# Conditional graph attention on one core: scores of batch pairs on sixteen tiles, attends on eight 64x32 tiles, a second adjacency buffer

## The diff under test

- `scores` takes two batches at once and places their blocks on all sixteen 32x32 tiles; before, eight tiles were in use. It waits until the scores before have all been turned.
- `attend` uses 64x32 tiles: each of eight head pairs has two matmuls of 64 rows and 32 columns; before, one matmul of 128 rows and 64 columns ran over a block with zeros. Half of its output goes to a bank of the ring, half to bank 7, and `add_heads` adds them in two instructions. Values are double-buffered.
- The adjacency has two buffers, one per half group, loaded a group ahead.
- The prologue: the self weights are loaded and split by output block instead of by input chunk, twelve matmuls on ones run ahead, seven banks go round, VectorE evicts the first 20 tokens' features, ScalarE rounds them, and GpSimd subtracts.

```diff
-        adj_sb = sb("adj_sb", [P, NB * M, L], I32)
+        adj_a = sb("adj_a", [P, NB * M, L], I32)
...
-        spare = sb("spare", [P, 2 * F])
-        v_bd = sb("v_bd", [P, GB, HP, 2 * DH])
+        adj_b = sb("adj_b", [P, 2 * F], I32)
+        adj_sb = [adj_a[:], adj_b[:, 0:NB * M * L].rearrange("p (a l) -> p a l", l=L)]
+        v_bd = [sb(f"v_bd{k}", [P, GB, HP, DH]) for k in range(2)]
...
-        aff = [psum[:, 3:5, :], psum[:, 5:7, :]]
+        aff = [psum[:, 0:2, :], psum[:, 2:4, :]]
...
-        MAIN = [("sum", 0, 0)]
-        for g in range(G):
-            ahead = 2 if g > 0 else 0
-            MAIN += [("self", g, o) for o in range(FC)] + [("query", g, o) for o in range(ahead)]
-            MAIN += [("sum", g + 1, 0)] * (g + 1 < G) + [("query", g, o) for o in range(ahead, HP * (1 + (g == G - 1)))]
+        RING = (6, 4, 5)
+        MAIN = [("sum", 0, 0)] + [("self", 0, o) for o in range(FC)] + [("sum", 1, 0)] + [("query", 0, o) for o in range(HP)]
+        for g in range(G - 2):
+            n = g + 1
+            MAIN += [("self", n, o) for o in range(FC)] + [("heads", g, 0), ("query", n, 0), ("query", n, 1), ("sum", n + 1, 0),
+                                                           ("query", n, 2), ("query", n, 3), ("heads", g, 1), ("query", n, 4),
+                                                           ("query", n, 5), ("heads", g, 2), ("query", n, 6), ("query", n, 7),
+                                                           ("heads", g, 3)]
+        MAIN += [("self", G - 1, o) for o in range(FC)] + [("heads", G - 2, 0)] + [("query", G - 1, o) for o in range(4)]
+        MAIN += [("heads", G - 2, 1)] + [("query", G - 1, o) for o in range(4, 10)] + [("heads", G - 2, 2)]
+        MAIN += [("query", G - 1, o) for o in range(10, 12)] + [("heads", G - 2, 3)]
+        MAIN += [("query", G - 1, o) for o in range(12, 16)] + [("heads", G - 1, b) for b in range(GB)]
+
+        def flip(hp, b):
+            return 2 * (hp // 2 % 2) + b % 2
+
+        def head_slot(hp):
+            return hp // 2 % 2 * (HP // 2) + hp // 4 * 2 + hp % 2
...
         def main_bank(u):
-            return bank[MAIN.index(u) % 3]
+            return bank[RING[MAIN.index(u) % 3]]
 
         def main_freed(u):
             kind, g, o = u
             if kind == "sum":
                 return onehot_done, g + 1
+            if kind == "heads":
+                return sf_added, g * GB + o + 1
...
             def load_adj(g, k):
-                if g * 2 + k > 0:
-                    sp.wait_ge(adj_step, (g * 2 + k - 1) * 5 + 3)
-                sp.dma_start(adj_sb[:].rearrange("p a l -> p (a l)"), adj[g, k]).then_inc(adj_full, 16)
+                if g > 0:
+                    sp.wait_ge(adj_step, ((g - 1) * 2 + k) * 5 + 3)
+                elif k == 1:
+                    sp.wait_ge(key_mm, NKEY)
+                sp.dma_start(adj_sb[k].rearrange("p a l -> p (a l)"), adj[g, k]).then_inc(adj_full[k], 16)
...
+            load_weight(WV)
             for c in range(FC):
                 sp.dma_start(xk_raw[:, c, 0:KH], xkT[0, :, c, :]).then_inc(xk_full[c], 16)
-                load_weight(WV + c)
+            for o in range(1, FC):
+                load_weight(WV + o)
...
-            kv_main(0, 0, first_ready)
-            kv_main(0, 1)
-            kv_main(0, 2)
+
+            def second_half(c):
+                pe.wait_ge(xk_split2, c + 1)
+
+            pe.wait_ge(ones_ready, 1)
+            for _ in range(WARM):
+                nc.tensor.matmul(bank[7][:, 0:P], ones[:], ones[:], start=True, stop=True)
+            for o in range(FC):
+                pe.wait_ge(w_split, split_index(WV) + o + 1)
+                kv_main(0, o, first_half if o == 0 else None)
             kv_sums(0)
...
-                elif g == G - 1 and b == GB // 2:
+                elif g == G - 1:
                     pe.wait_ge(q_kept, (g + 2) * HP)
-                if i >= 2:
-                    pe.wait_ge(s_done, i - 1)
+                if i > 0:
+                    pe.wait_ge(s_done, i)
                 else:
                     pe.wait_ge(val_kept, NVAL)
-                for hp in range(HP):
-                    cols = slice(hp // 2 * N, (hp // 2 + 1) * N)
-                    for j in range(4):
-                        to = (j ^ (hp % 2 * 2)) * MP
-                        mm = nc.tensor.matmul(aff[b % 2][to:to + M, hp % 2, cols], kT[j * MP:(j + 1) * MP, hp, i * M:(i + 1) * M],
-                                              qT[j * MP:(j + 1) * MP, hp, b * N:(b + 1) * N], start=True, stop=True)
-                mm.then_inc(aff_done, 1)
+                for r in range(4):
+                    for f in range(2):
+                        hp = r // 2 * 4 + f * 2 + r % 2
+                        cols = slice(r * N, (r + 1) * N)
+                        for k in range(2):
+                            for j in range(4):
+                                to = (j ^ flip(hp, b + k)) * MP
+                                mm = nc.tensor.matmul(
+                                    aff[k][to:to + M, f, cols], kT[j * MP:(j + 1) * MP, hp, (i + k) * M:(i + k + 1) * M],
+                                    qT[j * MP:(j + 1) * MP, hp, (b + k) * N:(b + k + 1) * N], start=True, stop=True)
+                mm.then_inc(aff_done, 2)
 
             def attend(g, b):
                 i = g * GB + b
+                own = fresh(("heads", g, b))
                 pe.wait_ge(wt_done, i + 1)
                 if b == 0:
-                    pe.wait_ge(v_full, (g + 1) * 16 * 8)
+                    pe.wait_ge(v_full[g % 2], (g // 2 + 1) * 16 * 4)
                     if g == 0:
                         pe.wait_ge(bout_full, 16 * 8)
                 if i > 0:
                     pe.wait_ge(sf_added, i)
                 for hp in range(HP):
-                    rows = slice(hp % 2 * 2 * DH, (hp % 2 + 1) * 2 * DH)
-                    mm = nc.tensor.matmul(out_ps[rows, hp // 2 * N:(hp // 2 + 1) * N], v_bd[:, b, hp, :],
-                                          wT[i % 2][:, hp % 2 * (HP // 2) + hp // 2, :], start=True, stop=True)
+                    f = hp // 2 % 2
+                    for e in range(2):
+                        rows, to = slice((e ^ f) * 2 * MP, ((e ^ f) + 1) * 2 * MP), (hp % 2 * 2 + e) * DH
+                        mm = nc.tensor.matmul((out_ps if f else own)[to:to + DH, hp // 4 * N:(hp // 4 + 1) * N],
+                                              v_bd[g % 2][rows, b, hp, :], wT[i % 2][rows, head_slot(hp), :],
+                                              start=True, stop=True)
                 mm.then_inc(pv_done, 1)
...
                 scores(g, 0)
                 self_features(n, 0)
                 self_features(n, 1)
-                scores(g, 1)
                 self_features(n, 2)
                 self_features(n, 3)
                 scores(g, 2)
-                scores(g, 3)
                 attend(g, 0)
...
-            def kv_out(u):
+            def kv_round(u):
                 h, o = divmod(u, FC)
                 toks = slice(h * KH, (h + 1) * KH)
-                act.wait_ge(kv_mm, u + 1)
-                ps = bank[early_bank(u)][:, 0:KH]
-                nc.scalar.activation(sf_kv[:, o, toks], ps, ACT.Identity, bias=bself_c[:, o:o + 1]).then_inc(kv_kept, 1)
-                nc.scalar.activation(kv_hi[:, o, toks], ps, ACT.Identity, bias=bself_c[:, o:o + 1]).then_inc(kv_rounded, 1)
+                act.wait_ge(kv_kept, u + 1)
+                nc.scalar.activation(kv_hi[:, o, toks], sf_kv[:, o, toks], ACT.Copy).then_inc(kv_rounded, 1)
...
-            def kv_low(u):
+            def kv_keep(u):
                 h, o = divmod(u, FC)
                 toks = slice(h * KH, (h + 1) * KH)
-                dve.wait_ge(kv_rounded, u + 1)
-                dve.wait_ge(kv_kept, u + 1)
-                nc.vector.tensor_tensor(kv_lo[:, o, toks], sf_kv[:, o, toks], kv_hi[:, o, toks].bitcast(F32),
-                                        ALU.subtract).then_inc(kv_split, 1)
+                dve.wait_ge(kv_mm, u + 1)
+                nc.vector.tensor_scalar(sf_kv[:, o, toks], bank[early_bank(u)][:, 0:KH], bself_c[:, o:o + 1], None, ALU.add
+                                        ).then_inc(kv_kept, 1)
 
             def edge_count(g, k):
                 i = g * 2 + k
-                dve.wait_ge(adj_full, (i + 1) * 16)
-                nc.vector.tensor_reduce(count[:], adj_sb[:], AX_X, ALU.add).then_inc(adj_step, 1)
+                dve.wait_ge(adj_full[k], (g + 1) * 16)
+                nc.vector.tensor_reduce(count[:], adj_sb[k], AX_X, ALU.add).then_inc(adj_step, 1)
...
             def add_heads(g, b):
                 i = g * GB + b
                 dve.wait_ge(pv_done, i + 1)
-                own = sf[g % 2][:, :, b, :]
-                nc.vector.tensor_tensor(own, out_ps.rearrange("p (c n) -> p c n", c=FC), own, ALU.add).then_inc(sf_added, 1)
+                own = sf[g % 2][:, :, b, :].rearrange("p (c q) n -> p q c n", q=2)
```

(166 more changed lines are left out.)

59 lines of the change are left out of this document (31 added, 28 removed).

## The program it belongs to

```python
def forward(v, q, adj, W_self, b_self, w_bias, b_bias, Wq, bq, Wk, bk, Wout, bout):   # 16 heads of 32, 20 keys
    q_exp = where(v.sum(-1) == 0, 0, q[:, None, :])
    self_feat = concat([v, q_exp], -1) @ W_self.T + b_self
    output = self_feat
    for d in range(2):                       # the adjacency, and its transpose
        A = (adj if d == 0 else swapaxes(adj, 1, 2))[:, :, :20, :]
        cond, vb = A.sum(-1), A @ w_bias + b_bias
        kv = self_feat[:, :20]
        qh, kh = heads(self_feat @ Wq[d].T + bq[d]), heads(kv @ Wk[d].T + bk[d])
        aff = einsum('bnhd,bmhd->bnhm', qh, kh) / sqrt(32)
        w = softmax(where(cond > 0, aff, -9e15) + vb)
        output += einsum('bnhm,bmf,hgf->bnhg', w, kv, Wout[d]) + bout[d]
    return v + relu(output)
```

## The kernel as it stood

| | before |
|---|---|
| time, median of 3 runs | 450.83 us (450.67 to 453.25) |
| profiled execution: its own time / its span | 452.71 / 450.4 us |
| TensorE matmul busy | 420.2 us (93%) |
| TensorE weight loads busy | 356.8 us (79%) |
| VectorE busy | 305.7 us (68%) |
| GpSimd busy | 219.9 us (49%) |
| ScalarE busy | 174.9 us (39%) |
| granted TensorE clock, share of full speed | 0.983 |
| score matmuls (L454), 2048 records | 35.0 us |
| attend matmuls (L469), 512 records | 37.4 us |

### Profiler output for the unedited kernel

One profiled execution on the slowest core, in us unless ns is written; L12 is line 12 of the kernel. 1 busy time (PEld: TensorE's weight loads), 2 busy tenths in 40 slices (PEclk: granted clock), 3 DMA queues, 4 the chain that ended last, 5 costly groups with the idle time before them and its releaser, 6 DMA issues.

```text
span 450.4 us, 10095 instructions
## 1 busy us (share of the span) xinstructions
PE 420.2 (93%) x4284; PEld 356.8 (79%) x4284; DVE 305.7 (68%) x385; ACT 174.9 (39%) x277; POOL 219.9 (49%) x171
## 2 busy tenths in 40 slices
PE   4999999999999999998999899989999999999933
PEld 3889988888798778877877787878777877899932
DVE  2171364431278976987797789778966896686885
ACT  4376280653334314523442353135323432443310
POOL 5500037131467806860695268527833681474652
PEclk9999999999999999999999999999998999999995
DMA  8670365541311335232524243434332313412322
GB/s 279 210 239 2 115 213 165 154 115 45 88 49 41 95 93 165 87 85 61 163 87 110 72 125 91 110 76 118 125 95 58 116 47 95 107 57 66 81 94 90
DMA packets 58891, 48.27 MB, mean 107 GB/s; under 512 B 29664, under 2 KB 44512, under 8 KB 58848
## 3 DMA queue, kind: packets, MB, share of 16 engines
q1 hardware_dynamic: 58848, 47.65, 36.7%
HBM read 35.31 MB, written 11.01 MB: 103 GB/s over the span
## 4 chain that ended last, share of the span: by engine, by line
PE 62%; DVE 20%; DMA 6%; issue 4%; SPq 3%; ACT 2%; POOL 2%; ACTq 0%; POOLq 0%
PE psum L323 17%; PE psum L324 16%; PE psum L325 16%; PE psum L454 7%; DMA adj_sb<-in_adj_dram 5%; PE psum L469 4%; DVE adj_sb L727 4%; DVE wT L799 3%; DVE t_red L785 3%; SPq L212 3%; DVE x_res L813 2%; DVE s L774 2%; DVE t_red L780 2%; PE psum L426 1%; DVE count L722 1%
## 5 line engine op out<-in xcount | busy, mean ns | idle before, releaser
L323 PE MATMUL psum<-sf_hi,wq_hi 128*128 128x512 f32 (+1 forms) x288 | 110.0, 382 | 0.9 <-DVE sf_lo L763 0.9
L324 PE MATMUL psum<-sf_lo,wq_hi 128*128 128x512 f32 (+1 forms) x288 | 105.6, 367 | 0.0
L325 PE MATMUL psum<-sf_hi,wq_lo 128*128 128x512 f32 (+1 forms) x288 | 105.4, 366 | 0.0
L597 ACT ACTIVATE qT<-psum,bq_c 128x512 f32<-128x512 f32 (+1 forms) x72 | 46.2, 642 | 128.2 <-PE psum L325 127.7
L940 POOL TENSOR_TENSOR x_lo<-x_raw,x_hi 128x864 fp32r<-128x864 f32 x16 | 33.0, 2061 | 73.9 <-ACT x_hi L568 73.9
L323 PEld LDWEIGHTS psum<-sf_hi,wq_hi 128*128 128x128 f32 x288 | 54.3, 188 | 14.7 <-issue 4.0
L324 PEld LDWEIGHTS psum<-sf_lo,wq_hi 128*128 128x128 f32 x288 | 54.3, 189 | 9.0 <-issue 1.0
L325 PEld LDWEIGHTS psum<-sf_hi,wq_lo 128*128 128x128 f32 x288 | 54.3, 189 | 9.1
L969 POOL TENSOR_TENSOR s<-s,comb 128x640 f32<-128x640 f32 x32 | 49.8, 1559 | 18.5 <-DVE s L774 17.9
L986 POOL TENSOR_TENSOR w<-s,t_red 128x640 f32<-128x640 f32 x32 | 43.8, 1372 | 19.9 <-DVE t_red L790 19.9
L469 PE MATMUL psum<-wT,v_bd 128*64 128x128 f32 x512 | 37.4, 291 | 16.6 <-DVE sf L806 9.2
(11 more groups left out here) (84 smaller groups left out, 752.5 us busy)
## 6 DMA issues: line engine op xcount, KB each, us to landing
x_res<-in_xT_dram SPq DMA_DIRECT2D x32, 256.0 KB, 2.7
out_dram<-x_res SPq DMA_DIRECT2D x32, 256.0 KB, 2.3
adj_sb<-in_adj_dram SPq DMA_DIRECT2D x16, 440.0 KB, 4.0
x_raw<-in_xrT_dram SPq DMA_DIRECT2D x16, 432.0 KB, 3.8
v_dram<-v_out SPq DMA_DIRECT2D x10, 256.0 KB, 2.3
v_bd<-v_dram SPq DMA_DIRECT2D x64, 40.0 KB
stage<-in_WkT_dram SPq DMA_DIRECT2D x8, 256.0 KB, 4.7
stage<-in_WoT_dram SPq DMA_DIRECT2D x8, 256.0 KB, 5.8
```

Source lines behind the costliest of these rows:

```text
L323: nc.tensor.matmul(ps, a_hi(c), b_hi(c), start=(c == 0), stop=False)
L324: nc.tensor.matmul(ps, a_hi(c), b_lo(c), start=False, stop=False)
L325: mm = nc.tensor.matmul(ps, a_lo(c), b_hi(c), start=False, stop=(close and c == FC - 1))
L597: nc.scalar.activation(qT[:, hp, toks], main_bank(("query", g, o))[:, 0:toks.stop - toks.start], ACT.Identity, bias=bq_c[:, hp:hp + 1]).th ...
```

## Measured

The kernel now needs 2.9% less time.

The changed kernel takes 438.21 us (median, 437.83 to 438.67) against 450.75 us (450.13 to 453.25) of the kernel before in the same comparison: a ratio of 0.9712, 95% interval 0.9674 to 0.975. It is faster, by 12.5 us where 33 us were forecast, and the time lies above the range of 409 to 430 us.

A forecast was written before the change was run, and what follows sets the result against it. TensorE was taken to bound the groups, then VectorE: 39.6 us a group, 3.8 us less. Six periods 23 us, last group 4, idle tail 2 and start about 4 sum to 33 us: 418 us, range 409 to 430 us.

The forecast's parts named there:

- the removal of the waits for the single buffer: Middle groups: a second adjacency buffer removes most of TensorE's head-sum waits (9.2 us in 7), 1.3 us a group.
- TensorE bounds the group, with VectorE second: Middle of the run: TensorE busy 38.40 of 39.00 us, VectorE 31.18 us of that window; a group takes 43.39 us.
- the term of the shorter matmuls: Middle groups: shorter scores and attends save about 0.4 and 0.5 us times four, 3.4 us a group.
- Scores at 0.7 us a batch: Score matmuls: sixteen tiles instead of eight cut a batch from 1.06 us to 0.7 us, between half and no gain.
- Attends at 0.6 us: Attend matmuls: 32 records on eight tiles, without the zero half, cut an attend from 1.09 us to 0.6 us.
- VectorE limits the group next, at 39.3 us: Middle groups: VectorE's 34.7 us busy, 2.6 us GpSimd waits, over 1 us others and split head sums: about 39.3 us.
- The start gains about 4 us: Kernel start: the new prologue, whose waits for the split weights were 6.5 us, saves about 4 us.
- The last group and the idle tail give 6 us: Kernel end: the last group's scores and attends save 4 us, the attends in the idle tail 2 us.
- The strongest way to the other side: Middle groups: paired score buffers and head sums in the ring stall TensorE about 5 us more each: 455 us; slower 0.03.

## Review

### Why the prediction was wrong in size and right in direction

**The main cause of the measured outcome.** In the middle of the run a group of four batches is a loop through two engines: scores, VectorE's list (its instructions for a group, in program order), an attend, the next scores. The second adjacency buffer takes a load out of this loop, and the shorter scores and attends take work off TensorE, which can show only once the load is out. With one adjacency buffer the new tiles took 44.04 us a group (43.34 us in the one group at full clock), no better than the 43.30 us of the kernel before, and the whole kernel 456.1 us; with the old tiles and a second buffer a group took 41.98 us, all of it TensorE's work, and the kernel 443.96 us; with both a group takes 40.72 us, and the kernel 438.21 us. Six groups took 260.8 us before, 251.8 us with the second buffer alone and 244.65 us with both: the buffer brings 9.0 us, and the shorter matmuls, with all else that was changed in the groups, 7.1 us on top of it. No run had the new attends, the split head sums or the doubled value buffer alone. The start gives 3.1 us back.

Of the 33 us forecast, six groups were to give 23 us and gave 16.1, the last group and the tail 6 and gave 1.5, the start 4 and lost 3.1. The direction was right, and so was the removal of the waits for the single buffer; the three sizes were not, the start's not even in sign.

**TensorE bounds the group, with VectorE second; shorter matmuls take 3.4 us off a group, and removed waits 1.3 us.** Half right. In the kernel before TensorE was busy 42.08 of the 43.30 us of a group, which looked like one limit with a small wait (us; busy of TensorE, its weight loads, VectorE, ScalarE, GpSimd; clock, DMA share, GB/s):

```profile
209.16:252.46 43.30, 42.08 (x478) 34.64 (x486) 35.29 (x44) 15.91 (x24) 25.37 (x19) 1.00 0.36 103
```

The chain of waits in the same trace ran through ScalarE, VectorE, SyncE and the load for 27.6 us of the next group (267.15 to 294.76), and with the load left in, the shorter matmuls brought nothing. The removed waits came as forecast: the second buffer alone took 1.5 us off a group (9.0 us by six). The step that failed is the term of the shorter matmuls: TensorE's busy time fell by 2.5 us a group and not 3.4 (253.76 to 238.80 us in six), and on top of the second buffer the group became only 1.2 us shorter (7.1 us by six), because TensorE then waits again.

**Scores at 0.7 us a batch.** Mis-sized: a pair takes 1.86 us, 0.93 us a batch. Most of it does not shrink with the columns: with half the columns in each matmul the pairs took 1.54 us on average instead of 1.90 us (24.7 and 30.4 us by 16). A straight line through the two, an estimate, leaves 1.18 us for no columns at all, or 9.2 ns for each of the 128 records with its weight load. On eight tiles the pair takes 2.23 us, and the kernel 442.36 us, so that the sixteen tiles are worth about 3.4 us in all. The Trainium skill, on the page "TensorE: Matmul & The Clock Gate", section "Measured speedup vs the span model", gives about 4 ns a tile for the issue of packed tiles. The float32 records of this trace take over twice that by the estimate, and the measurement decides.

**Attends at 0.6 us.** Right in the groups: 0.60 to 0.67 us, from 1.09 us.

**VectorE limits the group next, at 39.3 us.** Half right: VectorE is part of the limit, not all of it, and a group takes 40.7 us. VectorE is busy 35.5 us in it, near the estimate (34.7 us and the split head sums), but partly by luck: a whole group had 35.3 us before already. Its waits are the term that was mis-sized, 5.2 us and not 3.6 us: those for GpSimd are 2.4 us, near the 2.6 us forecast, and the others, for ScalarE and for scores above all, 2.8 us where a little over 1 us was allowed. That TensorE no longer sets the group alone shows where half the score columns took 3.4 us of TensorE's work out of six groups and only 0.9 us came through. The Trainium skill, "TensorEngine Tiling (Array Packing)", section "PSUM Bottleneck", says that tiling speeds up TensorE and not what drains PSUM, which may then be the limit. These runs agree in part: VectorE does limit next, but the instructions that read PSUM are only about 11 of its 35.5 us.

**The start gains about 4 us.** It lost 3.1 us. The first part did gain: the key matmuls start at 28.22 us instead of 31.65 us. The step that failed is that what follows was taken as unchanged, at a cost of nothing. The second adjacency buffer lies where the key weights are, so the first group's second tile is loaded only after the last key matmul; VectorE waits 4.6 us for it, the spread of its biases comes later, and the value stores stand behind that in SyncE's program. With this tile put back in the first buffer the first scores begin at 121.15 us instead of 125.65 us and the kernel takes 432.72 us. The values also go out in two stores a tile, 21.69 us instead of 17.14 us for all; with whole stores the first scores begin at 122.80 us and the kernel takes 435.96 us. If the two gains of 4.5 and 2.85 us added up, the first scores would begin at about 118.3 us, an estimate, 4.3 us before those of the kernel before and so about what was forecast; no run has both. Smaller losses lie in the key stage, where TensorE waits 2.1 us for the low halves that now come from GpSimd; no run took them apart.

**The last group and the idle tail give 6 us.** They gave 1.5 us. The two last attends took 1.18 us each instead of 2.0 us, as forecast, but a pair of scores ends in one piece, so VectorE's first turn of the last pair starts 1.90 us after the first matmul (415.05 to 416.95) instead of 1.20 us (428.76 to 429.96). From that matmul to the end of the span it is 20.9 us instead of 21.6 us, so 0.8 us of the 1.5 us lie there. A step that failed is that the pairing itself was priced at nothing. Earlier in the last 65.6 us one attend stood still for 1.59 us between two records (384.93 to 386.51). What held it there, and where the rest of the 6 us went, stays open.

**The strongest way to the other side,** a stall through paired score buffers and the shared ring, did not come: in the changed kernel TensorE waits for head sums 3.6 us in all.

### What to carry to other kernels

An engine that is busy 97% of a stage may still not set it alone: follow the chain once around a whole period, and count what each engine and each load puts into the loop. When two limits lie within a few per cent, price each part of a change with the other limit in place: the part that lifts the longer limit pays down to the next one, here 9.0 us, and the other part pays nothing until then. A new buffer is also a new lifetime: ask what lay in that memory at the start, and what stands behind its first load in the queue's program.

### What the runs showed of the hardware

A wait of TensorE was followed by a lower clock. In the changed kernel with one buffer the wait of 2.22 us before the last attend of a group is followed by a pair of scores of 2.52 us instead of 1.86 us, and the granted clock of the whole group is 0.96 (start us, us, what, idle before):

```profile
225.43 1.86 PE L480 MATMUL psum<-qT,kT 32*20 32x128 f32 x128
...
255.39 0.67 PE L499 MATMUL psum<-wT,v_bd 64*32 64x128 f32 x32 [2.22 <-DVE sf L835]
255.99 2.52 PE L480 MATMUL psum<-qT,kT 32*20 32x128 f32 x128
```

The 3.2 us from that attend on, in a window (columns as above, the clock third from the end):

```profile
255.40:258.60 3.20, 3.20 (x161) 2.34 (x161) 2.92 (x7) 0.00 (x0) 0.00 (x0) 0.66 0.08 16
```

The mean granted clock is 0.66 there, so part of the stretch ran at the lower of the two levels, 1.2 GHz. With one buffer this happened in four of the six groups, where that pair took 2.52 to 2.73 us.

The same VectorE multiplication of an adjacency tile takes 2.37 us while GpSimd works through 273.17 to 275.22 us and 1.02 us where GpSimd has just stopped, in the changed kernel (VectorE's instructions first, GpSimd's below):

```profile
273.78 2.37 DVE L758 TENSOR_TENSOR adj_a<-adj_a,wb_r 128x880 f32<-128x880 int32 x1
...
285.19 1.02 DVE L758 TENSOR_TENSOR adj_b<-adj_b,wb_r 128x880 f32<-128x880 int32 x1
```

```profile
273.17 2.05 POOL L979 TENSOR_TENSOR x_lo<-x_raw,x_hi 128x864 fp32r<-128x864 f32 x1
...
282.66 0.98 POOL L994 TENSOR_TENSOR x_sum<-x_pair 128x216 f32<-128x216 f32 x1
```

The longer one ends at 276.15 us, 0.93 us after GpSimd's instruction, and alone the multiplication takes 1.02 us: as if it had stood still until GpSimd's was done. The same shows at the start of the kernel with the first tile back in the first buffer, where VectorE's begins only 0.13 us behind GpSimd's, takes 2.87 us and ends 0.94 us after it:

```profile
62.00 2.87 DVE L769 TENSOR_TENSOR adj_a<-adj_a,wb_r 128x880 f32<-128x880 int32 x1
```

```profile
61.87 2.06 POOL L990 TENSOR_TENSOR x_lo<-x_raw,x_hi 128x864 fp32r<-128x864 f32 x1 [28.75 <-ACT x_hi L609]
```

The longer one stands on the chain of four of the six groups. No run moved GpSimd's work to test what lies behind it.
